# Value products of two key blocks in one step of eight, with a ring of ten exponential tiles and a newly searched order

### What is the reference?

```python
scores = jnp.einsum('bqhd,bkhd->bhqk', q, k) / np.sqrt(hd).astype(np.float32)
attn = jax.nn.softmax(scores, axis=-1)
o = jnp.einsum('bhqk,bkhd->bqhd', attn, v).reshape(Bq, Sq, D)
...
x_fused = jax.nn.silu(x_comb @ fus_w1.T + fus_b1) @ fus_w2.T + fus_b2
x = layer_norm(x + x_fused, gn_g, gn_b)
x_ffn = jax.nn.silu(x @ ffn_w1.T + ffn_b1) @ ffn_w2.T + ffn_b2
```

### What does the change do?

Two adjacent groups of value products, eight products, are made in one step. `prob` is a ring of ten tiles instead of two groups of four. The step of eight stands after the second score tile of the next pair in its chain. ScalarE waits for value products at one tile in eight. In the tail, half of the pre-activation is written into `hid` itself instead of a tile of its own, and the product overwrites it. A bias row is loaded into `x1` instead of a tile of its own. `SHIFTS` and the assumed duration of the step are new.

```diff
+PAIR = 2 * QH
+PAIRS = GROUPS // 2
+PROBS = PAIR + 2
...
-    "pv_group": [("pe", 1.0, 0.25)],
+    "pv_pair": [("pe", 1.86, 0.25)],
...
 SHIFTS = [
-    ("end_norm_u", 3, -6.0), ("stats_u", 6, -25.0), ("x_tokens", 1, 12.0), ("end_ranks", 7, 25.0),
-    ("a_channels", 1, -3.0), ("conv_guard", 6, 3.0), ("conv_guard", 7, -6.0), ("end_o_tokens", 7, 12.0),
-    ("logits", 5, -3.0),
+    ("chain end1", 4, -12.0), ("conv_guard", 7, -3.0), ("chain end0", 7, 6.0), ("local_out", 7, -25.0),
+    ("chain keys", 4, -12.0), ("split_low0", 1, 12.0), ("ranks", 6, 3.0), ("norm_t2", 6, 12.0),
+    ("ffn2", 3, 3.0), ("chain keys", 7, -3.0), ("guard", 6, 6.0), ("norm_t2", 2, 12.0),
+    ("chain local", 7, 3.0), ("norm_u", 5, -6.0), ("stats_t2", 4, 12.0), ("norm_u", 6, -3.0),
+    ("local_dot", 7, -12.0), ("chain local", 0, 12.0), ("local_sum", 0, -12.0), ("end_o_channels", 7, 12.0),
+    ("chain local", 0, 3.0),
 ]
...
 def scores(s, a, quad):
-    def product(g):
-        s.add("scores", a, ("pv_group", quad, g), (a, ("score_tile", quad, g * QH + QH - 1)),
+    def product(p):
+        s.add("scores", a, ("pv_pair", quad, p), (a, ("score_tile", quad, p * PAIR + PAIR - 1)),
...
     for n in range(TILES):
-        s.add("scores", a, ("score_tile", quad, n), (a, ("guard_rows", quad)), (a, ("pv_group", quad, n // QH - 2)),
-              banks=SCORE_PS)
-        if n % QH == QH - 1 and n >= QH:
-            product(n // QH - 1)
-    product(GROUPS - 1)
+        s.add("scores", a, ("score_tile", quad, n), (a, ("guard_rows", quad)), banks=SCORE_PS)
+        if n % PAIR == PROBS - PAIR - 1 and n >= PAIR:
+            product(n // PAIR - 1)
+    product(PAIRS - 1)
...
-        prob = sb("prob", [P, 2, QH, HN])
+        prob = sb("prob", [P, PROBS, HN])
...
-            def pv_group(b, quad, g):
-
-                half, j = g // NT, g % NT
-                after(pe, exp_made, b * 2 * TILES + quad * TILES + g * QH + QH)
-                if j == 0:
+            def pv_pair(b, quad, p):
+
+                u = b * 2 * TILES + quad * TILES + p * PAIR
+                half = p // (NT // 2)
+                after(pe, exp_made, u + PAIR)
+                if p % (NT // 2) == 0:
                     after(pe, o_copied, b * 4 + quad * 2 + half)
...
-                for h in range(QH):
-                    last = mm(o_ps[CG * h:CG * (h + 1), :], v_tok[:, j, quad * QH + h, :], prob[:, g % 2, h, :],
+                for k in range(PAIR):
+                    j, h = (2 * p + k // QH) % NT, k % QH
+                    last = mm(o_ps[CG * h:CG * (h + 1), :], v_tok[:, j, quad * QH + h, :], prob[:, (u + k) % PROBS, :],
                               start=(j == 0), stop=(j == NT - 1))
                 last.then_inc(pv_made, 1)
...
             def score_tile(b, quad, n):
-                after(act, score_full, b * 2 * TILES + quad * TILES + n + 1)
-                g, h = n // QH, n % QH
-                if h == 0 and not (isinstance(b, int) and b == 0 and quad == 0 and g < 2):
-
-                    after(act, pv_made, b * 2 * GROUPS + quad * GROUPS + g - 1)
-                nc.scalar.activation(prob[:, g % 2, h, :], score_ps[n % 2][:, :], ACT.Exp).then_inc(exp_made, 1)
+                u = b * 2 * TILES + quad * TILES + n
+                after(act, score_full, u + 1)
+                if u >= PROBS and u % PAIR == PROBS % PAIR:
+
+                    after(act, pv_made, (u - PROBS) // PAIR + 1)
+                nc.scalar.activation(prob[:, u % PROBS, :], score_ps[n % 2][:, :], ACT.Exp).then_inc(exp_made, 1)
...
-                to(half_t[:, :], tail_ps[:, :], bias=bias, scale=0.5).then_inc(tail_free, 1)
+                to(hid[:, m, h * HN:(h + 1) * HN], tail_ps[:, :], bias=bias, scale=0.5).then_inc(tail_free, 1)
```

More of the change, by code:

```diff
@@ L440, in scores @@
 def scores(s, a, quad):
-    def product(g):
-        s.add("scores", a, ("pv_group", quad, g), (a, ("score_tile", quad, g * QH + QH - 1)),
+    def product(p):
+        s.add("scores", a, ("pv_pair", quad, p), (a, ("score_tile", quad, p * PAIR + PAIR - 1)),
               (a, ("o_copy", quad, 0) if quad == 0 else ("o_copy", 0, 1)), (a, ("o_copy", 1, 0)),
               (a, ("global_v", 1)))
-        if g % NT == NT - 1:
-            s.add("scores", a, ("o_copy", quad, g // NT), (a, ("pv_group", quad, g)),
-                  (a - 1, ("o_tokens", quad, g // NT)))
+        if p % (NT // 2) == NT // 2 - 1:
+            h = p // (NT // 2)
+            s.add("scores", a, ("o_copy", quad, h), (a, ("pv_pair", quad, p)), (a - 1, ("o_tokens", quad, h)))
     for n in range(TILES):
-        s.add("scores", a, ("score_tile", quad, n), (a, ("guard_rows", quad)), (a, ("pv_group", quad, n // QH - 2)),
-              banks=SCORE_PS)
-        if n % QH == QH - 1 and n >= QH:
-            product(n // QH - 1)
-    product(GROUPS - 1)
+        s.add("scores", a, ("score_tile", quad, n), (a, ("guard_rows", quad)), banks=SCORE_PS)
+        if n % PAIR == PROBS - PAIR - 1 and n >= PAIR:
+            product(n // PAIR - 1)
+    product(PAIRS - 1)
 def local_attention(s, a):
@@ L523, in values @@
     for h in range(2):
-        s.add("tail", a, ("global_v", h), (a, ("a_channels", 1)), (a - 1, ("pv_group", 1, GROUPS - 1)), banks=TAIL_PS)
+        s.add("tail", a, ("global_v", h), (a, ("a_channels", 1)), (a - 1, ("pv_pair", 1, PAIRS - 1)), banks=TAIL_PS)
 def end_of_half(s, a, h):
@@ L607, in all_steps @@
         end_of_half(s, B - 1, h)
-    s.keep_from = (B - 1, ("pv_group", 1, GROUPS - 1))
+    s.keep_from = (B - 1, ("pv_pair", 1, PAIRS - 1))
     return s.plan(), s.turns("head")
@@ L667, in hybrid_kernel @@
         b1c = sb("b1c", [P, E * FC])
-        bc = sb("bc", [P, 10, C])
+        bc = sb("bc", [P, 9, C])
         gate_bc = sb("gate_bc", [P, E])
-        BC = {n: i for i, n in enumerate(["bv", "gv", "lq", "lk", "lv", "fus_b2", "gn_g", "gn_b", "ffn_b2", "fn_g"])}
+        BC = {n: i for i, n in enumerate(["bv", "gv", "lq", "lk", "lv", "fus_b2", "gn_g", "gn_b", "fn_g"])}
         fnb_bc = sb("fnb_bc", [P, C])
@@ L723, in hybrid_kernel @@
         tanh_t = sb("tanh_t", [P, HN])
-        half_t = sb("half_t", [P, HN])
         x1 = sb("x1", [P, NT, C])
@@ L747, in hybrid_kernel @@
         hid_e = [s[:, :, :].rearrange("p a b -> p (a b)").bitcast(F32)[:, 0:CAP] for s in stk]
-        x_e = prob[:, :, :, :].rearrange("p a b c -> p (a b c)")[:, 0:CAP]
+        x_e = prob[:, :, :].rearrange("p a b -> p (a b)")[:, 0:CAP]
         y_e = [kv_win[:, :, :, :].rearrange("p i w c -> p (i w c)")[:, k * CAP:(k + 1) * CAP]
@@ L935, in conv_prob @@
             if isinstance(b, int) and b == 0 and h == 1:
-                return prob[:, :, :, :].rearrange("p a b c -> p (a b) c")
+                return prob[:, 0:NT, :]
             return cprob[:, :, :]
@@ L1008, in hybrid_kernel @@
         FIRST_LOADS = 2 + 1 + 11 + 1
-        WEIGHT_LOADS = FIRST_LOADS + len(NAT) - FIRST + 3 + len(BC) - 1 + 2 + 2
+        WEIGHT_LOADS = FIRST_LOADS + len(NAT) - FIRST + 3 + len(BC) - 1 + 1 + 2 + 2
         block = ctx.enter_context(nc.Block())
@@ L1038, in _ @@
             wide = {"gv": g_in_b[2 * C:3 * C], "lq": t_in_b[0:C], "lk": t_in_b[C:2 * C],
-                    "lv": t_in_b[2 * C:3 * C], "fus_b2": fus_b2, "gn_g": gn_g, "gn_b": gn_b, "ffn_b2": ffn_b2,
+                    "lv": t_in_b[2 * C:3 * C], "fus_b2": fus_b2, "gn_g": gn_g, "gn_b": gn_b,
                     "fn_g": fn_g}
             loads += [(bc[:, BC[k], :], v.partition_broadcast(P)) for k, v in wide.items()]
+            loads.append((x1[:, 0, :], ffn_b2.partition_broadcast(P)))
             loads += [(fnb_bc[:, :], fn_b.partition_broadcast(P)), (gate_bc[:, :], gate_b.partition_broadcast(P))]
@@ L1325, in bias @@
                 if b == 0:
-                    pool.tensor_tensor(bc[:, BC["gn_b"], :], bc[:, BC["gn_b"], :], bc[:, BC["ffn_b2"], :], ALU.add)\
+                    pool.tensor_tensor(bc[:, BC["gn_b"], :], bc[:, BC["gn_b"], :], x1[:, 0, :], ALU.add)\
                         .then_inc(rows_summed, 1)
@@ L1544, in score_tile @@
                    q_stack[quad][0:KM, h, half * HN:(half + 1) * HN], start=True, stop=True).then_inc(score_full, 1)
-            def pv_group(b, quad, g):
-                half, j = g // NT, g % NT
-                after(pe, exp_made, b * 2 * TILES + quad * TILES + g * QH + QH)
-                if j == 0:
+            def pv_pair(b, quad, p):
[3 more added lines that the diff above has]
+                if p % (NT // 2) == 0:
                     after(pe, o_copied, b * 4 + quad * 2 + half)
-                if quad == 0 and g == 0:
+                if quad == 0 and p == 0:
                     tail_done(pe, b, ("global_v", 1))
-                for h in range(QH):
-                    last = mm(o_ps[CG * h:CG * (h + 1), :], v_tok[:, j, quad * QH + h, :], prob[:, g % 2, h, :],
+                for k in range(PAIR):
+                    j, h = (2 * p + k // QH) % NT, k % QH
```

(24 more changed lines are left out.)

### What does the profiler show before the change?

How to read it: one execution, slowest core, us unless ns; L and a number is a source line. 1 busy time by engine, 2 the same in 40 slices (tenths; PEclk the granted TensorE clock), 3 DMA queues, 4 the chain that set the end, 5 groups by cost and what they waited for, 6 DMA issues and landing times.

```text
span 1770.2 us, 24863 instructions
## 1 busy us (share of the span) xinstructions
PE 1577.0 (89%) x8383; PEld 751.1 (42%) x8383; DVE 1351.6 (76%) x2782; ACT 1014.1 (57%) x1939; POOL 676.8 (38%) x1027
## 2 busy tenths in 40 slices
PE   5668899999999999999999999999988988879973
PEld 2523332543444344434543454335433333457762
DVE  3168888789878987899789978997888963726770
ACT  1321466576757675866676767675766677134332
POOL 4111300203541443144324423453256354228882
PEclk7766899999999999999999999999999999999995
DMA  4272242052215320542144214421352011125437
GB/s 129 101 182 75 90 119 74 25 148 79 92 66 141 108 79 22 152 121 78 42 122 132 78 37 118 129 79 55 105 148 92 33 45 33 41 69 99 77 37 200
DMA packets 131732, 161.70 MB, mean 91 GB/s; under 512 B 18780, under 2 KB 98401, under 8 KB 131606
## 3 DMA queue, kind: packets, MB, share of 16 engines
q1 hardware_dynamic: 115734, 148.61, 28.3%
q0 software_dynamic: 13568, 7.31, 3.1%
q10 hardware_dynamic: 2304, 4.20, 0.6%
HBM read 103.36 MB, written 58.52 MB: 91 GB/s over the span
## 4 chain that ended last, share of the span: by engine, by line
PE 47%; DVE 20%; POOL 9%; ACT 7%; DMA 6%; issue 5%; SPq 4%; another core or an unknown queue 0%; POOLq 0%; DVEq 0%; ACTq 0%
PE bank L1555 9%; PE bank L1524 8%; PE bank L1543 8%; POOL t_d L1388 7%; DVE gmax L2151 7%; PE bank L1479 7%; PE bank L1398 3%; DVE cmax L2089 3%; ACT prob L1906 2%; PE bank L1592 2%; DMA kv_d<-lqkv 2%; PE bank L1471 2%; PE bank L1582 2%; PE bank L1493 1%; DVE ls L2185 1%
## 5 line engine op out<-in xcount | busy, mean ns | idle before, releaser
L1906 ACT ACTIVATE prob<-bank 128x512 f32<-128x512 f32 x1024 | 574.0, 596 | 296.3 <-PE bank L1543 276.4
L2151 DVE TENSOR_REDUCE gmax<-bank 128x1 f32<-128x512 f32 x1024 | 657.9, 681 | 48.0 <-PE bank L1524 43.1
L1524 PE MATMUL bank<-k_stack,q_stack 96*128 96x512 bf16 x1024 | 398.7, 396 | 32.1 <-DVE gmax L2151 22.4
L1543 PE MATMUL bank<-q_stack,k_stack 99*128 99x512 bf16 x1024 | 389.3, 386 | 29.6 <-ACT prob L1906 20.0
L1555 PE MATMUL bank<-prob,v_tok 128*32 128x512 f32 x2048 | 277.9, 616 | 0.0
L1310 POOL TENSOR_TENSOR lprod<-ql_tok,kv_win 128x640 f32<-128x640 f32 x64 | 100.8, 1595 | 316.0 <-DMA ql_tok<-ql_d 306.7
L1524 PEld LDWEIGHTS bank<-k_stack,q_stack 96*128 96x128 bf16 x1024 | 100.7, 99 | 273.4 <-DVE gmax L2151 166.9
L1317 POOL TENSOR_TENSOR lprod<-ls,kv_win 128x640 f32<-128x640 f32 x64 | 82.3, 1307 | 286.9 <-DVE ls L2206 286.9
L1543 PEld LDWEIGHTS bank<-q_stack,k_stack 99*128 99x128 bf16 x1024 | 99.8, 99 | 204.3 <-ACT prob L1906 140.2
L1388 POOL DMA_INDIRECT t_d<-kv_win,token_e x80 | 129.2, 1615 | 52.8 <-DVE kv_win L2492 28.7
L1479 PEld LDWEIGHTS bank<-cv_tok,cprob 128*128 128x128 f32 x960 | 117.8, 198 | 26.0 <-DVE t_tok L2118 13.9
(11 more groups left out here) (276 smaller groups left out, 2441.4 us busy)
## 6 DMA issues: line engine op xcount, KB each, us to landing
kv_win<-kv_d SPq DMA_DIRECT2D x32, 1280.0 KB
kv_d<-lqkv SPq DMA_DIRECT2D x64, 128.0 KB, 2.2
gparts_d<-cprob SPq DMA_DIRECT2D x24, 256.0 KB
gparts_d<-parts SPq DMA_DIRECT2D x24, 256.0 KB
q_stack<-gparts_d SPq DMA_DIRECT2D x32, 192.0 KB, 3.2
k_stack<-gparts_d SPq DMA_DIRECT2D x16, 384.0 KB, 5.1
rows_d<-rows SPq DMA_DIRECT2D x10, 528.0 KB
cprob<-rows_d SPq DMA_DIRECT2D x8, 660.0 KB
```

The source lines that it names most:

```text
L1524: mm(max_ps[max_bank(n)][:, :], q_stack[quad][0:KROWS, h, i * P:(i + 1) * P], key_slot(b, quad)[0:KROWS, h, j * HN:(j + 1) * HN], start=Tr ...
L1543: mm(score_ps[n % 2][:, :], key_slot(b, quad)[0:KM, h, j * P:(j + 1) * P], q_stack[quad][0:KM, h, half * HN:(half + 1) * HN], start=True, ...
L1906: nc.scalar.activation(prob[:, g % 2, h, :], score_ps[n % 2][:, :], ACT.Exp).then_inc(exp_made, 1)
L2151: v.tensor_reduce(gmax[:, h, i, j:j + 1], max_ps[max_bank(n)][:, :], AX.X, ALU.max)\
```

### How fast was the old version?

| | |
|---|---|
| median of three runs | 1774.67 us |
| profiled execution, its own time | 1771.89 us |
| its span | 1770.2 us |
| TensorE (PE) busy | 1577.0 us, 89% |
| VectorE (DVE) busy | 1351.6 us, 76% |
| ScalarE (ACT) busy | 1014.1 us, 57% |
| GpSimd (POOL) busy | 676.8 us, 38% |
| value products (L1555) on PE | 277.9 us busy, 2048 instructions |
| exponentials (L1906) on ACT | 574.0 us busy, 1024 instructions |
| maxima (L2151) on DVE | 657.9 us busy, 1024 instructions |

### Did it help?

Slower: a run takes 1.5% more time than it did.

The kernel got slower: 1804.57 us median (1797.97 to 1807.23, ten runs) beside 1775.94 us before (1771.37 to 1784.48, ten runs). The ratio is 1.0151, 95% interval 1.0131 to 1.0172.

What follows compares the result with a forecast made beforehand. TensorE was taken to bound the kernel between 208 and 1503 us, with VectorE close behind. From 1774.7 us, 9 us for cheaper value products and 5 us for the new order were taken off: 1760 us, range 1742 to 1777 us.

Steps and rivals of the forecast that it cites:

- The saving of a step of eight: TensorE's value products: a pair takes 1.86 us instead of 2.00, 0.14 us for each of 128 pairs, 18 us.
- Half of it lost behind VectorE: Where the chain runs through VectorE's reduces, a shorter TensorE only waits longer; half the 18 us, 9 us, counted.
- Waits for exponentials would shrink: On TensorE, score tiles' waits for exponentials, 19.7 us in 49 cases, can shrink somewhat; no separate size given.
- The searched order would bring 5 us: The new order of the engines' streams is worth a few more microseconds, counted as 5 us.
- The way to the other side: 1.86 us TensorE blocks delay maxima, ScalarE runs dry; 0.15 us lost per pair, about 1785 us; slower by over 0.5%: 0.11.
- The rest 0: Tail's half value in place (same instructions and waits) and bias row in another tile, outside the loop: 0 us.

### Why was the prediction wrong?

The forecast was 1760 us with 64% on faster, and the kernel took 1804.57 us against 1775.94 us, a ratio of 1.0151.

**The main cause.** Value products that were made for four tiles at a time, with four tiles of slack, are made for eight at a time, with two tiles of slack. The plan of all engines that comes out of that interlocks less well: in the stretch that holds the value products TensorE stands for 105 us instead of 75 us, and that stretch is 36 us longer. The standing is joined by a lower clock: the granted clock is at its lower level (1.2 GHz) for 88.7 us of that stretch instead of 37.5 us. Ahead of two of these stretches the trace shows TensorE standing for 2.60 and for 2.21 us. The lower clock costs about 23 us, an estimate from the busy time at that level, and with it the 18 us that the steps of eight save are gone.

The runs take the step apart, each with a plan made anew and ratios to the kernel before. Slack two alone, groups of four: 1.0101. Both groups of a pair late and together as well: 1.0294. Those made as one step of eight: 1.0199. The new list of moves (`SHIFTS`) on that: 1.0151, the change as measured. In points of the ratio, in this order, the plan with thin slack costs 1.0, the gathering 1.9, the back-to-back products give 0.95 back and the moves 0.5.

Part of this stands in the plan itself, which can be worked out from kernel.py without a run. By its own assumed durations the plan of the kernel before ends at 1539.8 us, that of the kernel after at 1548.9 us. From the first value product to the last, TensorE's steps are 18.6 us shorter in it, and the time between them is 28.2 us longer (192.7 us against 164.5). With slack two alone the plan ends at 1545.0 us, with both groups late and together at 1565.9 us, with those as one step of eight at 1554.8 us: the order in which these kernels were measured. Two others don't fall in line: groups of four with the new moves (plan 1549.1 us, measured 1.0064) and steps of eight with slack four (1560.9 us, 1.0134). So the plan's end is a sign and no forecast. It assumes one clock; what the lower clock costs isn't in it.

**The saving of a step of eight: right.** It was put at 0.14 us for each of 128 pairs, 18 us of TensorE time. In the trace the median step holds TensorE for 1.86 us, and the products' busy time fell from 277.9 to 257.9 us. Counted until the next matmul starts, the sum fell only from 261 to 249 us, as nine of the 128 steps met the lower clock and took 2.4 to 3.6 us. With the new order kept and the steps taken apart again, the first group four tiles earlier, the kernel took 1815.14 us (1.0226), so the step of eight is worth 13 us in that order. The Trainium skill, TensorEngine Tiling (Array Packing), Key Properties, says that tiles of the array work independently and that different ones can load weights and multiply in parallel. By that, the trace agrees: the second four products add 0.86 us, not another 1.00.

**Half of it lost behind VectorE, nothing worse: the step that failed.** Of the 18 us the forecast let 9 reach the end and counted the rest as idle time. It treated a shorter TensorE as a gain that could at worst be idle, and left the order as if it could be kept. It can't be: with the kernel before's streams kept and only the groups turned into steps of eight, the kernel took 1879.57 us, 6.0% more. A stream fixed beforehand is fitted to the length and place of each step. The price of fitting it again was a term of the sum that was missing, and it is larger than the saving: 30 us of standing against 18 us. A term for the clock was missing too. The granted clock of the whole kernel was 0.932 to 0.941 in the executions of the kernel before and 0.927 to 0.933 in those of the kernel after, so the lower clock isn't a matter of the traced execution alone.

**Waits for exponentials would shrink: right in sign, without effect.** They went from 19.7 us to 17.2 us, and ScalarE stands before its exponentials as long as it did (295.6 us against 296.3 us). The wait that grew is that of the maxima's matmuls for VectorE's reduces, 11.9 us to 29.2 us; the forecast had no term for it. While TensorE makes a step of eight it makes no maxima, and afterwards it makes them faster than VectorE takes them at 0.60 us each. This last link is read from the timeline and not tested alone; groups late together, slower still, waited only 17.0 us there and more for exponentials, 27.6 us. What the plans share is the standing time, not one kind of wait.

**The searched order would bring 5 us: wrong in what it was set against.** The 21 new moves gain 0.5% on steps of eight (1810.07 us with the old list), about 8 us, so the size was fair. But they start from a plan that is 2.0% slower, which the nine old moves on steps of eight show.

**The way to the other side: right in kind, short in size.** It was given as steps that delay the maxima and leave ScalarE dry with two tiles ahead, for 1785 us. As it is worded, 0.15 us lost at each of 128 pairs beyond what is saved, it gives 1774.7 + 19 = 1794 us; 1785 comes out only if 9 us of saving are taken off. VectorE did wait 12.5 us more for the maxima. ScalarE did not run dry more than before (295.6 us against 296.3 us). A kernel with two more tiles of slack, its bias and gain rows shared to make room, was 0.75% faster (1805.71 us, against 1818.02 us with the same sharing and slack two), but its plan is no shorter (1560.9 us against 1554.8 us), and the slower one has two VectorE operations of over 4 us beside GpSimd that it has not. So a share of the slack isn't shown by it. What the rival left out is the gathering itself, the larger part, and the clock.

**The rest 0: not contradicted.** The sum itself gives 1760.7 us, put down as 1760. The half value in place alone measured 1.0016 (0.9995 to 1.0038).

**What stays open.** Every new plan is another packing, and with the same steps another list of moves shifts the time by 0.5 to 0.6%. The 1.9% of the gathering stands well above that, the 1.0% and the 0.75% of the slack not by much, and in both of these comparisons the slower kernel also has a VectorE operation that takes over 4 us instead of 1.2 us beside GpSimd, the faster one none. No run changed the clock alone, so how much of the loss would be left at one clock is an estimate. The loss may be a property of the greedy packing with late products rather than of every order of them; no order that makes steps of eight pay was found or ruled out here.

### What carries over to other kernels?

Where engines' streams are fixed beforehand, a step that is cheaper by itself is to be priced together with the order that it forces: ask how many tiles must be gathered before it can start, how many can be made while it waits, and which long steps may come to stand next to it. A cheap first look is the old order with the new step put in its place; if that is much slower, the gain has to be won back by a new plan before any of it counts. Where a planner fixes the streams, its own total for the new plan is a sign that costs nothing: here it was 9 us longer though TensorE's steps were 18.6 us shorter. And the standing time of the busiest engine in the stretch, length less busy time, shows such a loss at once. Where its busy time doesn't fall by what was saved, look at the granted clock of the stretch.

### What did the runs show of the hardware that had not been expected?

An operation of VectorE with two inputs in SBUF took up to 6.27 us instead of 1.22 us beside two large additions of GpSimd. VectorE and GpSimd in the timeline of the kernel after (start, length):

```profile
1071.03 2.37 POOL L1333 TENSOR_TENSOR a_old<-a_old,bc 128x1024 f32<-128x1024 f32 x1
1071.62 5.17 DVE L2075 TENSOR_TENSOR cprob<-cprob 128x1024 f32<-128x1024 f32 x1
1073.33 2.36 POOL L1335 TENSOR_TENSOR t_old<-t_old,fnb_bc 128x1024 f32<-128x1024 f32 x1
1076.71 0.68 DVE L2158 TENSOR_REDUCE gmax<-bank 128x1 f32<-128x512 f32 x1
```

and all such operations of that line (duration ns: least, median, most):

```profile
L2075 DVE TENSOR_TENSOR cprob<-cprob x8: 1216/1224/6265, 89.9 to 1276.5; 128x1024 f32<-128x1024 f32 x8
```

GpSimd's second addition ends at 1073.33 + 2.36 = 1075.69, and VectorE's ends 1.1 us later, about its usual length: it looks as if it had only run once GpSimd was done. The other long one begins at 528.7 us, beside the last 0.5 us of another GpSimd instruction (from 528.25 us, 0.97 us long) and then the same pair of additions, and ends 1.1 us after the second too. Together they hold VectorE for (5.17 - 1.22) + (6.27 - 1.22) = 9.0 us more, of the 11.8 us that VectorE is busy longer in the loop, and both stand in the chain that ended last. Behind each of them the granted clock fell to the lower level (at 536.0 us and at 1078.8 us), after TensorE had stood for 2.21 us and for 2.91 us beside it. The Trainium skill, GPSIMD Engine Reference, Specifications, says that GpSimd shares its SBUF interfaces with VectorE, with contention when VectorE runs an operation with two SBUF inputs. By that, the trace agrees: 5.17 and 6.27 us instead of 1.22.

Whether the two meet follows from the order. The kernel before has no such operation of this line over 1.87 us; one on 32 partitions takes 3.37 us at 98.8 us, ahead of the loop. Steps of eight with two tiles of slack and shared rows have them (most: 4.99 us), the same with four tiles of slack don't (most: 1.23 us), which may be most of that run's 13 us. Groups of four with a slack of two have one of 4.50 us on the line of the low parts. It isn't the main cause: the streams of before with steps of eight (1879.57 us; most: 1.23 us) and the two groups late together (1828.77 us; most: 1.22 us) are slower without it. No run changed this alone, so its share in the changed kernel's loss stays open: the 9.0 us and what the clock took behind them at most.
